# Feed-forward weights in tile order, fetched as float32 by SyncE and converted on chip

**Profiler page.** How to read it: one execution, slowest core, us unless ns; L and a number is a source line. 1 busy time by engine, 2 the same in 40 slices (tenths; PEclk the granted TensorE clock), 3 DMA queues, 4 the chain that set the end, 5 groups by cost and what they waited for, 6 DMA issues and landing times.

```text
span 6231.4 us, 65438 instructions; the slowest of 8 cores (6187.7 to 6231.4 us)
## 1 busy us (share of the span) xinstructions
PE 4031.0 (65%) x19072; PEld 1840.6 (30%) x19072; DVE 2034.0 (33%) x3203; ACT 1032.9 (17%) x1966; POOL 445.2 (7%) x426
## 2 busy tenths in 40 slices
PE   3244464444444444444446639999899899999997
PEld 1021122222222222222222214444344344443443
DVE  3544434444444444444442240111111111111111
ACT  4200002333333333333330110000000000000000
POOL 0000000000000000000000001111111111111111
PEclk7577675555555555555557859999999999999999
DMA  4411110000000000000003107768668767686686
GB/s 170 165 27 21 31 27 17 1 1 1 1 1 1 1 1 1 1 1 1 1 1 88 21 6 74 74 62 83 63 67 79 68 66 77 61 87 63 65 81 102
DMA packets 705641, 273.39 MB, mean 44 GB/s; under 512 B 686847, under 2 KB 686976, under 8 KB 700684
## 3 DMA queue, kind: packets, MB, share of 16 engines
q0 software_dynamic: 689744, 194.05, 30.9%
q1 hardware_dynamic: 15548, 75.15, 3.5%
HBM read 452.69 MB, written 8.39 MB: 74 GB/s over the span
## 4 chain that ended last, share of the span: by engine, by line
PE 52%; DVE 17%; DMA 9%; ACT 8%; issue 7%; DVEq 5%; PEldq 1%; ACTq 1%; PEld 0%; SPq 0%; POOLq 0%
PE psum L1166 24%; PE psum L1198 7%; DMA arena<-Wd 5%; DVE arena L851 5%; DVEq L274 5%; ACT psum L856 4%; PE psum L838 4%; PE psum L940 4%; DVE psum L915 2%; ACT arena L928 2%; PE psum L653 2%; PE psum L881 2%; PE psum L716 2%; PE psum L987 2%; DVE arena L621 2%
## 5 line engine op out<-in xcount | busy, mean ns | idle before, releaser
L1166 PE MATMUL psum<-arena 128*128 128x512 bf16 x7040 | 1523.2, 379 | 17.8 <-DMA arena<-Ws_gate 17.8
L1166 PEld LDWEIGHTS psum<-arena 128*128 128x128 bf16 x7040 | 689.2, 98 | 851.4 <-issue 22.4
L1198 PE MATMUL psum<-arena 128*128 128x512 bf16 x3520 | 801.8, 386 | 144.6 <-DMA arena<-Wd 96.6
L838 PE MATMUL psum<-arena 64*128 64x512 bf16 (+1 forms) x640 | 262.2, 565 | 546.2 <-ACT psum L856 535.5
L856 ACT ACTIVATE psum<-psum,arena 128x256 f32<-128x256 f32 (+7 forms) x256 | 305.9, 1195 | 1692.4 <-DVE arena L851 1692.4
L1176 DVE TENSOR_TENSOR arena<-arena,psum 128x1024 bf16<-128x1024 bf16 x110 | 134.4, 1221 | 1341.7 <-PE psum L1166 1341.7
L1198 PEld LDWEIGHTS psum<-arena 128*128 128x128 bf16 x3520 | 340.6, 99 | 605.9 <-issue 234.3
L928 ACT ACTIVATE arena<-psum 128x256 bf16<-128x256 f32 x1152 | 420.8, 383 | 557.2 <-DVE psum L915 339.4
L1172 ACT ACTIVATE arena<-psum 128x1024 bf16<-128x1024 f32 x110 | 112.6, 1024 | 2266.9 <-PE psum L1166 2266.9
L915 DVE TENSOR_TENSOR psum<-psum,arena 128x256 f32<-128x256 f32 x1152 | 442.1, 427 | 105.9 <-PE psum L906 97.6
L906 PE MATMUL psum<-arena 64*128 64x128 bf16 x2304 | 303.9, 285 | 230.6 <-ACT arena L928 184.8
(11 more groups left out here) (90 smaller groups left out, 2512.6 us busy)
## 6 DMA issues: line engine op xcount, KB each, us to landing
arena<-Wg POOLq DMA_DIRECT2D x88, 512.0 KB, 6.5
arena<-Wu POOLq DMA_DIRECT2D x88, 512.0 KB, 6.5
arena<-Wd POOLq DMA_DIRECT2D x128, 352.0 KB, 5.4
arena<-x_fm SPq DMA_DIRECT2D x32, 1024.0 KB, 5.1
arena<-x_own_fm SPq DMA_DIRECT2D x32, 512.0 KB, 4.0
arena<-Ws_gate POOLq DMA_DIRECT2D x22, 512.0 KB, 7.2
arena<-Ws_up POOLq DMA_DIRECT2D x22, 512.0 KB, 7.0
arena<-Ws_down POOLq DMA_DIRECT2D x32, 352.0 KB, 5.6
```

Source lines behind the costliest of these rows:

```text
L838: nc.tensor.matmul(PS(b, 0, nn), lq, kv[bs:bs + 64, h2 * T + c * 512: h2 * T + c * 512 + nn], start=True, stop=True),
L1166: nc.tensor.matmul(PS(b), w[:, f * 128:(f + 1) * 128], ln2v[:, f * NQ + c * 512: f * NQ + c * 512 + 512], start=fr, stop=la),
L1198: nc.tensor.matmul(PS(b), w[:, c * 128:(c + 1) * 128], hsb[:, c * NQ + c2 * 512: c * NQ + c2 * 512 + 512], start=fr, stop=la),
```

**Timings so far.**

| what | before |
|---|---|
| measured time, median of 2 runs | 6250.57 us (6246.3 to 6254.84) |
| span of the profiled execution, slowest core | 6231.4 us |
| PE busy, whole span | 4031.0 us (65%) |
| DVE busy, whole span | 2034.0 us (33%) |
| ACT busy, whole span | 1032.9 us (17%) |
| DMA queue of software transfers | 194.05 MB, 30.9% of 16 engines' span |
| DMA queue of hardware transfers | 75.15 MB, 3.5% |
| PE busy from 5250 to 5500 us (feed-forward) | 236.26 of 250 us |
| ACT busy in the same stretch | 11.66 us |
| DVE busy in the same stretch | 40.78 us |
| DMA share and rate in the same stretch | 0.74, 72 GB/s |

**Reference program.**

```python
shared = silu(x @ Ws_gate) * (x @ Ws_up) @ Ws_down
scores = softmax(xf @ W_g)                       # 8 experts
topk_scores, topk_idx = top_k(scores, 2)
combine = zeros((T, 8)).at[arange(T)[:, None], topk_idx].add(topk_scores)
gate = silu(einsum('td,edh->teh', xf, Wg))       # every expert, every token
up = einsum('td,edh->teh', xf, Wu)
out = einsum('teh,ehd->ted', gate * up, Wd)
routed = einsum('ted,te->td', out, combine)
return routed + shared
```

**Modification.** The host reorders the feed-forward weights: one array holds, for every unit and chunk, the gate and up tiles as 128 rows of 2048 float32, the other the down tiles as 128 rows of 1408 float32, each as it will lie on chip. SyncE issues the fetches, without conversion, into two staging tiles of 8 KB per partition. ScalarE copies the gate and down tiles, VectorE the up tiles, into the bf16 buffers that the matmuls read as before. Matmuls, silu, products and sums are the same.

```diff
+    dGU = nc.dram_tensor("ffn_gu", [10, 11, 2, 128, E], F32, kind="ExternalInput").ap()
+    dDN = nc.dram_tensor("ffn_dn", [10, FT, 128, FH_E], F32, kind="ExternalInput").ap()
...
+    o_raw = [A.alloc(T * 4), A.alloc(T * 4)]
+    def emit_ffn(u, cexp):
...
-            sch.op("gpsimd", lambda v=wgc, c=ci, f=wg_src: nc.gpsimd.dma_start(
-                out=v.rearrange("p (a b) -> p a b", b=128), in_=f(c)),
-                writes=(f"wgc{r}",), dma=f"wgc{r}")
-            sch.op("gpsimd", lambda v=wuc, c=ci, f=wu_src: nc.gpsimd.dma_start(
-                out=v.rearrange("p (a b) -> p a b", b=128), in_=f(c)),
-                writes=(f"wuc{r}",), dma=f"wuc{r}")
+            raw_g = A.view(o_raw[0], 0, 128, T, F32)
+            raw_u = A.view(o_raw[1], 0, 128, T, F32)
+            sch.op("sync", lambda v=raw_g, c=ci: nc.sync.dma_start(
+                out=v, in_=dGU[u, c, 0]), writes=("raw0",), dma="raw0")
+            sch.op("sync", lambda v=raw_u, c=ci: nc.sync.dma_start(
+                out=v, in_=dGU[u, c, 1]), writes=("raw1",), dma="raw1")
+            sch.op("scalar", lambda o=wgc, i=raw_g: nc.scalar.copy(out=o, in_=i),
+                   reads=("raw0",), writes=(f"wgc{r}",))
+            sch.op("vector", lambda o=wuc, i=raw_u: nc.vector.tensor_copy(o, i),
+                   reads=("raw1",), writes=(f"wuc{r}",))
...
-            sch.op("gpsimd", lambda v=wdc, f2=fo, f=wd_src: nc.gpsimd.dma_start(
-                out=v.rearrange("p (a b) -> p a b", b=128), in_=f(f2)),
-                writes=(f"wdc{r}",), dma=f"wdc{r}")
+            raw_d = A.view(o_raw[r], 0, 128, FH_E, F32)
+            sch.op("sync", lambda v=raw_d, f2=fo: nc.sync.dma_start(
+                out=v, in_=dDN[u, f2]), writes=(f"raw{r}",), dma=f"raw{r}")
+            sch.op("scalar", lambda o=wdc, i=raw_d: nc.scalar.copy(out=o, in_=i),
+                   reads=(f"raw{r}",), writes=(f"wdc{r}",))
```

More of the change, by code:

```diff
@@ L1208, in emit_ffn @@
                 reads=(f"ps{db[0]}", f"ps{db[1]}", "xown"), writes=("xown",))
[L1210 to L1220, removed]
+    for u in range(10):
+        emit_ffn(u, None if u < 2 else u - 2)
     sch.barrier()
@@ L1326, in _host_consts2, with _host_ffn @@
     return sel8
+def _host_ffn(Wg, Wu, Wd, Wsg, Wsu, Wsd):
+    Wg, Wu, Wd, Wsg, Wsu, Wsd = (np.asarray(w, np.float32)
+                                 for w in (Wg, Wu, Wd, Wsg, Wsu, Wsd))
+    gu = np.empty((10, 11, 2, 128, E), np.float32)
+    dn = np.empty((10, FT, 128, FH_E), np.float32)
+    for u in range(10):
+        if u < 2:
+            cut = slice(u * FH_E, (u + 1) * FH_E)
+            pair, down = (Wsg[:, cut], Wsu[:, cut]), Wsd[cut]
+        else:
+            pair, down = (Wg[u - 2], Wu[u - 2]), Wd[u - 2]
+        for k, w in enumerate(pair):
+            gu[u, :, k] = w.reshape(FT, 128, 11, 128).transpose(2, 1, 0, 3).reshape(
+                11, 128, E)
+        dn[u] = down.reshape(11, 128, FT, 128).transpose(2, 1, 0, 3).reshape(
+            FT, 128, FH_E)
+    return dict(ffn_gu=gu, ffn_dn=dn)
 _PROG_CACHE = {}
@@ L1341 @@
         W_g=np.asarray(L0_ffn_W_g, np.float32),
-        Wg=np.asarray(L0_ffn_Wg, np.float32), Wu=np.asarray(L0_ffn_Wu, np.float32),
-        Wd=np.asarray(L0_ffn_Wd, np.float32),
-        Ws_gate=np.asarray(L0_ffn_Ws_gate, np.float32),
-        Ws_up=np.asarray(L0_ffn_Ws_up, np.float32),
-        Ws_down=np.asarray(L0_ffn_Ws_down, np.float32),
-    )
+    )
+    weights.update(_host_ffn(L0_ffn_Wg, L0_ffn_Wu, L0_ffn_Wd, L0_ffn_Ws_gate,
+                             L0_ffn_Ws_up, L0_ffn_Ws_down))
     bq = np.asarray(L0_attn_bq, np.float32).reshape(FT, 128).T.copy()
```

**Predicted.** TensorE was taken to bound the feed-forward stage, waiting in the down product on fetches issued too late. Saving 152 us there and 8 us on the first weights, 6250.6 - 160 gives about 6090 us, range 6065 to 6140.

**Effect.** The edit saved 2.5% of the run time.

The changed kernel takes 6091.94 us (6088.54 to 6095.35, 2 runs) against 6250.57 us: a ratio of 0.9747 with a 95% interval of 0.9719 to 0.9775, 158.6 us less.

The account below looks back on a forecast made before the run.

Parts of the forecast that it names:

- What bounded the kernel: Feed-forward stage, about 2.47 ms: TensorE sets the pace, waiting only in the down product, 96.6 us on Wd, 24.7 on Ws_down.
- The window after: Down fetches: each waits only for the conversion that empties its staging tile, leaving about 8 us for a landing.
- The copies: Conversions on ScalarE and VectorE: about 2.0 us per gate tile, 2.4 up, 1.4 down; none should reach TensorE.
- The sum of the down stages: Ten down stages: 952 us now, near 80 us each after the change, 152 us saved.
- the first weights: Wait ahead of the first gate matmul: 17.8 us becomes 8 to 10 (load 5, copy 2), 8 us more saved.
- The way to the other side: Gate, up: doubled bytes stretch landings beyond 8 us; 2 us in each of 110 chunks gives 6460 us; slower 0.06.

**Why the prediction was right, and where a step of it missed.**

**What bounded the kernel.** The prediction said that TensorE sets the pace of the feed-forward stage and waits only in the down product, where a fetch may not be issued before the tile before the last is consumed. That is the main cause of the gain: the staging tiles let a down fetch be issued earlier, so that none is late any more, and the 121.3 us that TensorE waited for down weights are gone. The converting fetches did not have to be faster. Put alone into the kernel before, four down buffers instead of two brought 6089.7 us against 6245.2 us on the same chip, the changed kernel's time, with old layout, GpSimd queue and conversion kept and landings even longer (6.3 us instead of 5.4). The changed kernel with its down fetches held back to the old moment took 6211.0 us at best, against 6253.3 us for the kernel before on the same chip, with 103.1 us of waiting for the copies, though its landings stayed at 4.3 us. A faster landing alone brings a part: with the new layout as the only change the kernel took 6159.9 us at best against 6245.2.

**How lateness turns into time.** Two buffers in turn share it. The kernel before, three down tiles of TensorE and the fetch for the third:

```profile
4169.46 4.91 PE L1198 MATMUL psum<-arena 128*128 128x512 bf16 x22 [0.31 <-DMA arena<-Ws_down]
...
4175.03 1.06 POOL L1191 DMA_DIRECT2D arena<-Ws_down  x1 [4.28 <-PE psum L1198]
...
4175.42 4.91 PE L1198 MATMUL psum<-arena 128*128 128x512 bf16 x22 [1.05 <-DMA arena<-Ws_down]
...
4180.48 4.91 PE L1198 MATMUL psum<-arena 128*128 128x512 bf16 x22 [0.15 <-DMA arena<-Ws_down]
```

The first tile ends at 4174.37 and frees its buffer; the fetch into it is issued 0.66 us later, and the third tile, which reads it, starts at 4180.48, 6.11 us after the buffer came free. So two tiles take 4.91 + 6.11 = 11.02 us. TensorE waits 1.05 and 0.15 us in them, 0.60 us per tile: half of the 1.20 us by which 6.11 exceeds the 4.91 us of a tile, and one gap is long where the next is short. Cutting the matmuls into short pieces costs a little more, as 22 alone take 4.91 us where an unbroken stage needs 4.75 us per tile (76 us for 16). Over all 160 tiles the 121.3 us of waiting on Wd and Ws_down are 0.76 us per tile, since some landings took longer than these (Wd's took 5.1 to 9.9 us, 5.4 at the median). With the new layout alone the median landing was 0.9 us shorter, and 54.7 us of waiting remained.

**The window after.** The prediction gave a fetch about 8 us to land. The timeline after shows ScalarE's copies of successive down tiles:

```profile
4372.90 1.37 ACT L1187 CAST arena<-arena 128x1408 bf16<-128x1408 f32 x1 [3.38 <-PE psum L1193]
...
4374.34 19.32 SPq L1185 DMA_DIRECT2D arena<-ffn_dn  x5
4377.65 1.37 ACT L1187 CAST arena<-arena 128x1408 bf16<-128x1408 f32 x1 [3.38 <-PE psum L1193]
...
4382.39 1.36 ACT L1187 CAST arena<-arena 128x1408 bf16<-128x1408 f32 x1 [3.38 <-PE psum L1193]
```

The fetch is issued at 4374.34, when a copy has emptied the staging tile, and that tile's next copy starts at 4382.39: 8.05 us for a landing of 4.3. All idle time ahead of the 160 down copies is put down to TensorE, none to a DMA:

```profile
L1187 ACT CAST arena<-arena 128x1408 bf16<-128x1408 f32 x160 | 217.5, 1366 | 557.5 <-PE psum L1193 557.5
```

The Trainium skill's page "DMA: Bandwidth & Descriptors", section "Rules for kernel authors", row "Overlap DMA with compute", advises to issue the DMA early and to wait for it late, so that its fixed setup cost overlaps. The kernel before with four down buffers agrees: its down tiles took 6.3 us to land, and TensorE waited for none of them.

**The copies.** Estimated at 2.0, 2.4 and 1.4 us, they took 1.89 us (gate, ScalarE), 1.22 us (up, VectorE) and 1.37 us (down, ScalarE). None is ever waited for after the first chunk, as predicted. They cost nothing that shows, and they bought nothing either that four buffers without any copy did not (6089.7 us).

**The sum of the down stages.** The prediction put a down stage at about 80 us: 76 us of matmuls, 1.7 to 2.4 us for the last VectorE product, 1.7 us of lowered clock. Measured: (773.1 + 22.8) / 10 = 79.6 us. It started from 952 us for the ten stages before, where the page has 801.8 + 144.6 = 946.4; both sides were about 5 us too high, and the saving was 150.5 us where 152 was forecast. For 28.7 us of it the matmuls themselves were busy for less time. By the lengths of the pieces in the two timelines about 11 us of this are clock (13 pieces with a stretch at the lowered clock before, 7 after), and most of the rest comes from 107 pieces having become 10, at about 0.16 us each. The lowered clock stayed in seven of the ten stages, seen as 77.82 us instead of 76.13.

**The step that failed: the first weights.** The prediction took the 17.8 us wait ahead of the first gate matmul for a wait on the landing and replaced it by a load of 5 us and a copy of 2, 8 us of gain. It is 18.8 us after. The timeline after shows what fills it:

```profile
3723.70 1.22 DVE L1116 CAST arena<-psum 128x1024 bf16<-128x1024 f32 x1 [4.00 <-PEq L263]
3725.10 1.28 ACT L456 ACT_TABLE_LOAD   x1 [46.29 <-SPq L263]
3726.47 7.89 ACT L1123 ACTIVATE arena<-arena 128x2048 bf16<-128x2048 bf16 x4
3734.57 0.33 SPq L1146 DMA_DIRECT2D arena<-ffn_gu  x1
...
3740.37 1.90 ACT L1150 CAST arena<-arena 128x2048 bf16<-128x2048 f32 x1 [6.01 <-DMA arena<-ffn_gu]
```

About 11 us of the wait lie ahead of the fetch: the last product of the routing, a table load and four silu operations, with a barrier behind them. Only the rest, 5.8 us from issue to copy and 1.90 us for the copy, belongs to the weights; these two were sized well. In the kernel before the fetch was issued 11.4 us into the wait, and only 6.4 us belonged to it, with no copy behind:

```profile
3731.82 1.15 POOL L1155 DMA_DIRECT2D arena<-Ws_gate  x1 [91.02 <-SPq L263]
...
3738.18 22.16 PE L1166 MATMUL psum<-arena 128*128 128x512 bf16 x92 [17.81 <-DMA arena<-Ws_gate]
```

The wait was named by what ended last, the DMA, and read as if all of it were the DMA's. That the predicted total of 6090 us was 2 us from the measured 6092 all the same is luck: the timed executions differ by 158.6 us, the feed-forward stages of the two traces by 150.8 us, and the 8 us between them happen to be the size of the 8 us that did not come. No run separates them from the spread between executions.

**The way to the other side.** The prediction feared that twice as many bytes, on eight cores at once, would stretch the landings beyond 8 us and make TensorE wait in gate and up too. That did not come. In the stretches after that were looked at (three down stages and one gate and up stage) the DMA engines moved 148 to 157 GB/s at a DMA share of 0.42 to 0.47, and of the 7040 gate and up matmuls only the first waited. Whole-row fetches of 1 MB landed in 4.8 us, and with the weights left in their old order, in rows of 512 bytes, the 704 KB of a down tile landed in 5.0 us.

**What to carry to other kernels.**

Before changing layout, queue or type of a transfer that is waited for, look at when it is issued: if its buffer comes free too late, more buffers can bring the whole gain (here two more did). With two buffers in turn, work of T per tile and a fetch that makes a tile ready L after its buffer came free, L being longer than T, a tile costs (T + L) / 2, so half of L - T is what there is to gain per tile. A staging tile that a copy empties early is a further buffer in effect; count it as one when asking which part of a change did the work. And split a wait into what came before the issue of the DMA that ended it and what came after.

**What the runs showed of the hardware that was not expected.**

VectorE converted 2048 columns of float32 in SBUF to bf16 in 1.22 us, the time that it takes for 1024 columns of an operation on two tensors, one of them in PSUM (1.22 us for the sum at L1199 and for the product at L1169); the estimate had scaled such an operation to 2.4 us. The Trainium skill's page "VectorE: DVE Perf Modes", section "Mode 2×_2P — use both read ports for one tensor", says that an operation with one source, such as a copy within SBUF, can read the two halves of its tensor through both read ports and give two results per cycle, and that an operation on two tensors cannot. These rows agree: twice the columns in the same time.

After one and the same idle gap of 2.43 us TensorE's granted clock fell in some stages and not in others: the stage that begins at 4358.35 in the trace after ran at the full 2.4 GHz throughout (granted clock 1.00, 76.13 us), the one at 4588.86 lost 1.69 us (granted clock 0.50, which is 1.2 GHz, from 4589.86 to 4591.86; 77.82 us). In the kernel before, 3 of the 8 expert stages of the profiled core began with such a loss (44 matmuls in 11.34 us), 5 did not (9.66 us).
